# VectorE's place for the dense activations in the second graph layer of a four-layer graph network

## The chip, the cores and the metric

The program runs on one core of one Trainium2 chip. The metric is the device time of one execution in microseconds (us). The core has five engines, each with an instruction stream of its own that it works through in order: TensorE (PE; its weight loads are shown as PEld), VectorE (DVE), ScalarE (ACT), GpSimd (POOL) and SyncE (SP, which here only issues transfers). They meet through semaphores alone.

## What is computed

50000 nodes of 128 float32 features pass through four graph layers over 25000 edges sorted by destination. Each layer is added to its input, and every row is normalized:

```python
x = _layernorm(x + _L0_gnn_ref(...))      # gated messages, GRU, batch norm
x = _layernorm(x + _L1_gnn_ref(...))      # relu(agg @ W.T + b)
x = _layernorm(x + _L2_gnn_ref(...))      # the layer of this study
x = _layernorm(x + _L3_gnn_ref(...))      # three attention layers

def _L2_gnn_ref(h, edge_index, ln_gamma, ln_beta, W, b):
    hn = _layernorm(h, ln_gamma, ln_beta)
    msg_src = hn * inv_sqrt_out[:, None]
    agg = jax.ops.segment_sum(msg_src[src], dst, num_segments=n)
    message = agg * inv_sqrt_in[:, None]
    return jnp.concatenate([hn, message], axis=1) @ W.T + b
```

The first attention layer of `_L3_gnn_ref` begins with `elu(x @ (W1 + s1W) + ...)` on every node, and for nodes without edges that is its whole result.

## The kernel before

The function `layer2` does two things side by side. The edges are held as 128 partitions of 196 consecutive edges. They are handled in U = 98 units of two edges per partition. For a unit the kernel gathers the sources' rows (`got`), scales them into messages (`m`), sums them along each partition (`acc`, the walk, a running sum whose every unit needs the unit before), and for the "home rows", the destination nodes of these edges, computes the layer's full result (`y`, normalized to `x3`) and the next layer's product of it (class `Next`: transposed `ninT`, product `npN`, kept as `npre`). The other thing is dense: the class `Hidden` takes one group of 512 nodes per unit, four tiles of 128 rows, and computes the first attention layer's `elu` for rows that have no edge. `Hidden.product` multiplies a tile into one of two PSUM banks `hpP`, `Hidden.exp` on ScalarE takes the exponential from the bank into `he`, `Hidden.elu` on VectorE copies the 8 score columns into `hsd` (L1567) and writes `hh` = max(min(e, 1), x) from the bank (L1568), `Hidden.turn` transposes `hh` on TensorE and `Hidden.take` copies that out on ScalarE. A tile's bank is free for the tile two further on when L1568 has read it:

```python
pe.wait_ge(self.s_h, tile_upto(i, b, t) - len(banks))   # Hidden.product, len(banks) == 2
v.wait_ge(self.s_e, tile_upto(i, b, t))                 # Hidden.elu
```

The order of work is written out by hand, as a list of stages for each engine. The function `turns` goes through the units; in round t it calls each stage of the list, in the order of the list, for unit t minus the stage's lag. With AL = 4, VectorE's round t of `layer2` is: `weight` of unit t (L1815, the messages' degree factor; it waits for the gather), `elu` of tiles 0 and 1 of group t-3, `walk` of unit t-1 (L1823 and L1825; it waits for ScalarE's messages of that unit, made in the round before), `total` of unit t-3 (L1836 and L1840 make `y` from TensorE's `pY`, L1175 and L1179 its mean and variance), and `elu` of tiles 2 and 3 of group t-3. TensorE's and ScalarE's rounds are these, with the calls written short (half 0 is tiles 0 and 1, half 1 tiles 2 and 3); neither is edited:

```python
# TensorE (L1801)
[(A.product half 0, AL - 1), (turn, 1), (N.product 0, 6), (A.turn half 1, AL), (A.product half 1, AL - 1),
 (n_turn, 5), (product, 2), (N.product 1, 6), (A.turn half 0, AL - 1)]
# ScalarE
[(weigh, 0), (A.exp half 0, AL - 1), (A.take half 1, AL), (N.keep 0, 6), (take, 1), (A.exp half 1, AL - 1),
 (rows, 4), (N.take, 5), (N.keep 1, 6), (A.take half 0, AL - 1)]
```

TensorE's `turn` (L1774 and L1775) transposes the home rows and the sums, and waits for the walk of its unit (`s_walk`). GpSimd issues, in unit order, two gathers and then the four small operations of `scale`, which turn the mean and variance of the unit four back into scale and shift; each waits for `total`. SyncE issues nine transfers in a round, the first after the walk being L1723.

Of the kernel before, what the change touches and what calls it, by code (L numbers as in the profile page):

```python
# [21 lines left out]
RG = RING  # L22
# [7 lines left out]
U = T // 2  # L30
# [362 lines left out]
def turns(eng, count, ring, stages, step=None, per=0, start=0, tail=()):  # L393

    if start == count:
        return
    lags = max(lag for _, lag in stages)
    first, peel = start // ring, -(-lags // ring)  # L400

    def whole(i, k, edge):
        for f, lag in stages:
            back, slot = divmod(k - lag, ring)
            if not edge or start <= ring * (i + back) + slot < count:
                f(i + back, slot)

    for i in range(first, first + peel):
        for k in range(ring):
            whole(i, k, True)  # L410
    with eng.Fori(first + peel, count // ring) as i:
        if step:
            step.loop(i - (first + peel), int(per * ring))
        for k in range(ring):
            whole(i, k, False)
    if step:
        step.done(count // ring - first - peel)
    end = max([count + lags] + [at + 1 for at, _ in tail])
    for i in range(count // ring, -(-end // ring)):
        for k in range(ring):  # L420
            whole(i, k, True)
            for at, f in tail:
                if at == ring * i + k:
                    f()


def prime(eng, *sems):

    for s in sems:
        eng.sem_inc(s, RG)  # L430


def upto(i, k, before=0):

    return RG * i + (k + 1 + RG - before)
# [737 lines left out]
def moments(v, step, gate, st, mv, x, n):  # L1173
    for j in range(n):
        last = v.bn_stats(st[:, j, :], x[:, j, :])  # L1175
    step(last)
    v.sem_inc(gate, 1)
    for j in range(n):
        last = v.bn_aggr(mv[:, j, :], st[:, j, :])  # L1179
    return last  # L1180
# [25 lines left out]
AL = 4  # L1206
# [471 lines left out]
def layer2(nc, K):  # L1678
# [3 lines left out]
    with phase(nc) as (ctx, sems):  # L1682
# [3 lines left out]
        def ps(name, shape):  # L1686
            return ctx.enter_context(nc.psum_tensor("l2_" + name, shape, F32))
# [6 lines left out]
        A = Hidden(nc, K, 0, sb, ps, sem, [ps(f"hpP{j}", [P, 512]) for j in range(2)])  # L1694
# [16 lines left out]
        with nc.Block() as block:  # L1711
            accg, cg, x3g = slots(K["accd"][1]), homes_of(K["c"]), homes_of(K["rows"][0])

            @block.sync
            def _(sp):
                def load(i, k):
                    sp.wait_ge(s_y, upto(i, k, RG))
                    sp.dma_start(flat(home[:, k]), cg[RG * i + k]).then_inc(s_hold[k], 16)

                def store_acc(i, k):  # L1720
                    sp.wait_ge(s_walk, upto(i, k))
                    sp.sem_inc(s_spgate, 1)
                    sp.dma_start(accg[RG * i + k], flat(acc[:, k])).then_inc(s_accst[k], 16)  # L1723

                def store_x3(i, k):
                    sp.wait_ge(s_x3, upto(i, k))
                    sp.dma_start(x3g[RG * i + k], flat(x3[:, k])).then_inc(s_x3st[k], 16)

                A.free(sp)
                N.free(sp)  # L1730
                for s in (*s_accst, *s_x3st):
                    sp.sem_inc(s, 16)
                turns(sp, U, RG, [(load, 0), (store_acc, 1), (store_x3, 5), (lambda i, k: N.store(sp, i, k), 7),
                                  (lambda i, b: A.load(sp, i, b), AL - 3), (lambda i, b: A.store_h(sp, i, b), AL + 1),
                                  (lambda i, b: A.store_hT(sp, i, b), AL + 1)],
                      tail=[(U + 1, lambda: load(XI, XK)), (U + 9, lambda: store_x3(XI, XK)), (U + 11, lambda: N.store(sp, XI, XK))])
                A.landed(sp)
                N.landed(sp)
                for k in range(RG):
                    sp.wait_ge(s_x3st[k], 16 * (units(k) + 1 + int(k == XK)))  # L1740
# [67 lines left out]
            @block.vector  # L1808
            def _(v):
                step = Steps(v, s_v)  # L1810

                def weight(i, k):
                    v.wait_ge(s_got[k], 32 * i + 32)
                    v.wait_ge(s_walk, upto(i, k, RG))
                    v.tensor_tensor(m[:, k, :, D], got[:, k, :, D], K["isq_in"][:, bass.ds(2 * RG * i + 2 * k, 2)],  # L1815
                                    ALU.mult).then_inc(s_w, 1)

                def walk(i, k):
                    v.wait_ge(s_m, upto(i, k))
                    v.wait_ge(s_turn, upto(i, k, RG))  # L1820
                    v.wait_ge(s_accst[k], 16 * i + 16)
                    v.wait_ge(s_walk, upto(i, k, 1))
                    step(v.scalar_tensor_tensor(acc[:, k, 0, :], acc[:, (k - 1) % RG, 1, :],  # L1823
                                                K["cont"][:, bass.ds(2 * RG * i + 2 * k, 1)], m[:, k, 0, :], ALU.mult, ALU.add))
                    v.scalar_tensor_tensor(acc[:, k, 1, :], acc[:, k, 0, :], K["cont"][:, bass.ds(2 * RG * i + (2 * k + 1), 1)],  # L1825
                                           m[:, k, 1, :], ALU.mult, ALU.add).then_inc(s_walk, 1)

                def extra():
                    v.wait_ge(s_ext, 1)
                    v.tensor_copy(acc[:, XK, 0, :], pE[:, 0:W]).then_inc(s_walk, 1)  # L1830

                def total(i, k, n=2):
                    v.wait_ge(s_mm, upto(i, k))
                    v.wait_ge(s_x3, upto(i, k, RG))
                    for t in range(n):
                        last = v.scalar_tensor_tensor(y[:, k, t, :], K["rowb"][:, :], acc[:, k, t, D:W], pY[:, t * D:(t + 1) * D],  # L1836
                                                      ALU.mult, ALU.add)
                    step(last)
                    for t in range(n):
                        last = v.scalar_tensor_tensor(y[:, k, t, :], home[:, k, t, 0:D],  # L1840
                                                      K["irs2B"][:, bass.ds(2 * RG * i + (2 * k + t), 1)], y[:, k, t, :],
                                                      ALU.mult, ALU.add)
                    last.then_inc(s_y, 1)
                    v.wait_ge(s_y, upto(i, k))
                    moments(v, step, s_gate, st[:, k], mv[:, k], y[:, k], n).then_inc(s_mv, 1)

                step(v.memset(acc[:, RG - 1, 1, :], 0.0))
                prime(v, s_w, s_walk, s_y, s_mv)
                A.prime_v(v)
                turns(v, U, RG, [(weight, 0), (lambda i, b: A.elu(v, i, b, 0, (0, 1)), AL - 1), (walk, 1), (total, 3),  # L1850
                                 (lambda i, b: A.elu(v, i, b, 1, (0, 1)), AL - 1)], step, 3,
                      tail=[(U + 3, extra), (U + 6, lambda: total(XI, XK, 1))])

# [622 lines left out]
```

## Time and profile before

| what | value |
|---|---|
| median of 3 runs | 6764.5 us (6762.54 to 6764.67) |
| profiled execution: its own time, and the span of its core | 6766.35 us, 6764.4 us |
| TensorE's mean granted clock over the span | 0.862 of full speed |
| `layer2`'s stretch, from 2720 to 3700 us | 980 us, 14% of the span |
| busy in that stretch: PE, DVE, ACT, POOL | 739.61, 439.11, 536.45, 330.50 us |
| granted clock, DMA share and traffic in that stretch | 0.85, 0.63, 214 GB/s |

The profiled execution is 1.85 us longer than the median of the three runs. A full granted clock of TensorE is 2.4 GHz and is written 1.00; its other level, 1.2 GHz, is 0.50, and a number between is a mean over a stretch. The DMA share is the mean busy share of the core's 16 DMA engines. An idle engine is a cost only where something that sets the end waits for it.

### The profile page before, as it was taken

The page shows a single profiled execution, that of the slowest core. Times are in us where ns is not written, and L with a number is a line of the kernel's source. Part 1 is how long each engine was busy: PE and PEld are TensorE (multiplying, and loading weights), DVE is VectorE, ACT ScalarE, POOL GpSimd, SP SyncE. Part 2 cuts the span into 40 slices and gives each one's busy share as a digit, 9 for nine tenths or more (in the row PEclk, how much of TensorE's full clock was granted, in tenths as well). Part 3 has the DMA queues.
Part 4 walks back from the last instruction along what each step waited for, and adds up shares of the span by engine and source line. Part 5 has one row for each costly group of instructions (what it writes and reads, how often), then busy time and mean ns, then how long its engine had stood idle before and what let it go on. Part 6 is the DMA issues. An engine that isn't in the chain of part 4 may idle for free. (4 is left out here: it accounts for less than half of the span.)

```text
span 6764.4 us, 114499 instructions
## 1 busy us (share of the span) xinstructions
PE 4369.9 (65%) x20838; PEld 3184.2 (47%) x20838; DVE 3967.9 (59%) x13563; ACT 3527.3 (52%) x9054; POOL 4046.6 (60%) x4449
## 2 busy tenths in 40 slices
PE   1222229997436666677776979996658882067785
PEld 0111114453225555566665758885547772034443
DVE  4444435666768887444444456665467773087776
ACT  0111114445858888555555545554646662058887
POOL 2777777773566664333332746665736665747776
PEclk9999999998557777888888989998779996589998
DMA  5222226544966666566666869996659993034443
GB/s 197 44 44 44 44 41 121 126 132 153 284 178 206 207 209 204 186 214 216 218 218 209 293 221 349 353 355 221 195 173 320 318 317 96 9 98 132 132 132 98
DMA packets 789947, 1235.12 MB, mean 183 GB/s; under 512 B 254262, under 2 KB 398078, under 8 KB 788152
## 3 DMA queue, kind: packets, MB, share of 16 engines
q1 hardware_dynamic: 641608, 1015.13, 45.0%
q0 software_dynamic: 148208, 218.65, 14.1%
q14 instruction: 99, 0.81, 0.0%
q8 instruction: 32, 0.52, 0.0%
HBM read 580.93 MB, written 656.29 MB: 183 GB/s over the span
## 5 line engine op out<-in xcount | busy, mean ns | idle before, releaser
L486 POOL DMA_INDIRECT g_got<-rows,srcb x588 | 586.2, 997 | 559.1 <-DVE g_diff L2165 419.1
L486 POOL DMA_INDIRECT g_seen<-sd,srcb x588 | 566.2, 963 | 251.8 <-issue 191.8
L486 POOL DMA_INDIRECT g_got<-rows,hidx x588 | 589.4, 1002 | 179.2 <-issue 178.9
L2336 PE MATMUL g_pY<-g3w,g_dT 128*128 128x512 f32 (+1 forms) x1568 | 550.5, 506 | 0.0
L486 POOL DMA_INDIRECT l_got<-x,edge_idx x393 | 373.1, 949 | 243.2 <-DVE l_bu L1398 138.3
L640 PE MATMUL e_psT<-ident,e_acc 128*128 128x128 f32 x196 | 92.7, 473 | 627.7 <-DVE e_acc L595 627.7
L665 ACT ACTIVATE e_attv<-e_logit,batt 128x1 f32<-128x1 f32 x196 | 57.7, 294 | 755.8 <-DVE e_logit L582 755.8
L486 POOL DMA_INDIRECT e_xs<-in_x,e_slot x392 | 379.9, 969 | 119.4 <-issue 109.1
L1550 PE MATMUL g_bank<-g2d,g_hx 128*128 128x264 f32 x1568 | 408.6, 390 | 0.0
L2336 PEld LDWEIGHTS g_pY<-g3w,g_dT 128*128 128x128 f32 x1568 | 303.0, 198 | 219.4 <-issue 202.2
L640 PEld LDWEIGHTS e_psT<-ident,e_acc 128*128 128x128 f32 x196 | 35.7, 182 | 743.2 <-DVE e_acc L595 390.2
L2395 ACT ACTIVATE g_heads<-g_pY,g_s 128x128 f32<-128x128 f32 x1176 | 320.7, 383 | 100.8 <-PE g_pY L2336 100.2
L1185 POOL TENSOR_SCALAR l_shift<-l_mv 128x2 f32<-128x2 f32 (+1 forms) x99 | 22.1, 224 | 556.3 <-DVE l_mv L1179 556.3
L495 POOL DMA_INDIRECT agg<-e_res,e_oslot x196 | 317.9, 1622 | 59.8 <-issue 59.4
L2388 ACT COPY g_dT<-g_pT 128x512 f32<-128x512 f32 (+1 forms) x294 | 153.8, 523 | 367.5 <-PE g_pT L2320 361.7
L1567 DVE COPY l_hsd<-l_hpP 128x8 f32<-128x8 f32 x392 | 64.4, 164 | 463.9 <-ACT l_he L1558 463.3
L582 DVE CUSTOM_DVE_ANT_0 e_junk<-e_xs,att 128x256 f32<-128x256 f32 x196 | 83.4, 426 | 401.7 <-DMA e_xs<-in_x,e_slot 401.7
L1582 ACT COPY l_hhT<-l_hpT 128x512 f32<-128x512 f32 x196 | 115.1, 587 | 376.1 <-PE l_hpT L1575 371.3
L1935 PE MATMUL g_lpP<-g3d,g_lx 128*128 128x140 f32 x1568 | 310.4, 344 | 0.0
L1550 PEld LDWEIGHTS g_bank<-g2d,g_hx 128*128 128x128 f32 x1568 | 271.1, 192 | 53.5 <-issue 1.2
L2176 DVE TENSOR_REDUCE g_weighed<-g_heads 128x128 f32<-128x768 f32 x196 | 284.9, 1482 | 16.9 <-ACT g_heads L2395 15.8
L2320 PE MATMUL g_pT<-ident,g_diff 128*128 128x128 f32 x980 | 167.3, 286 | 192.6 <-DVE g_diff L2165 191.2
(514 smaller groups left out, 15258.1 us busy)
## 6 DMA issues: line engine op xcount, KB each, us to landing
g_pre<-home_pre SPq DMA_DIRECT2D x198, 264.0 KB
rows<-g_h SPq DMA_DIRECT2D x198, 256.0 KB
rows<-l_hh SPq DMA_DIRECT2D x98, 512.0 KB, 3.6
turned<-l_hhT SPq DMA_DIRECT2D x98, 512.0 KB, 4.4
g_hx<-turned SPq DMA_DIRECT2D x98, 512.0 KB
rows<-g_hh SPq DMA_DIRECT2D x98, 512.0 KB
turned<-g_hhT SPq DMA_DIRECT2D x98, 512.0 KB, 5.1
accd<-g_acc SPq DMA_DIRECT2D x196, 256.0 KB
```

The lines of the kernel that those rows point to most:

```text
L486: return pool.indirect_dma_start(dst, None, table, bass.IndirectOffsetOnAxis(idx, 0))
L495: return pool.indirect_dma_start(table, bass.IndirectOffsetOnAxis(idx, 0), src, None, compute_op=ALU.add)
L582: v.tensor_tensor_reduce(junk[:, k, :], xs[:, k, 0:2 * D], K["att"][:, :], 1.0, 0.0, ALU.mult, ALU.add, logit[:, k:k + 1]).then_inc(s_logi ...
L640: pe.transpose(psT[:, k % 2, 0:P], acc[:, k, 0:D], K["ident"][:, :]).then_inc(s_turn, 1)
L1550: last = pe.matmul(bank[:, 0:WIDE[self.n]], self.x[:, b, at:at + P], rhs, start=False, stop=(kb == self.kb - 1))
L1582: act.copy(self.hT[:, b, :, half * 2 * P:(half + 1) * 2 * P], self.pT[:, :, :]).then_inc(self.s_hT, 1)
L1935: last = pe.matmul(to, self.x[:, b, at:at + P], self.K["g3d"][:, kb, :], start=False, stop=(kb == 1), skip_group_check=True)
L2176: last = v.tensor_reduce(weighed[:, k % 2, t, :], heads[:, t].rearrange("p h c -> p c h"), AX.X, ALU.add)
L2320: last = pe.transpose(pT[:, (2 * kb + t) * P:(2 * kb + t + 1) * P], diff[:, k % 2, t, kb * D:(kb + 1) * D], K["ident"][:, :])
L2336: last = pe.matmul(to, dT[:, k % 2, kb, t * P:(t + 1) * P], rhs, start=(kb == 0), stop=(kb == KB - 1))
L2388: act.copy(dT[:, k % 2].rearrange("d b r -> d (b r)"), pT[:, 0:KB * 2 * P]).then_inc(s_dT, 1)
L2395: last = act.activation(heads[:, t, hd, :], pY[:, t, hd * C:(hd + 1) * C], ACT.Copy, scale=alpha[:, hd, bass.ds(2 * RG * i + (2 * k + t), 1)])
```

## The change

One line, the list of VectorE's stages in `layer2`. The `elu` of tiles 0 and 1 moves from second place to fourth, behind `walk` and `total`. No instruction's operands, no lag and no other engine's list is changed.

```diff
-                turns(v, U, RG, [(weight, 0), (lambda i, b: A.elu(v, i, b, 0, (0, 1)), AL - 1), (walk, 1), (total, 3),
+                turns(v, U, RG, [(weight, 0), (walk, 1), (total, 3), (lambda i, b: A.elu(v, i, b, 0, (0, 1)), AL - 1),
                                  (lambda i, b: A.elu(v, i, b, 1, (0, 1)), AL - 1)], step, 3,
                       tail=[(U + 3, extra), (U + 6, lambda: total(XI, XK, 1))])
```

First place: VectorE in the loop's body, from a round's `weight` (L1815) on. Before, the copy and the maximum of tiles 0 and 1 (`hsd`, `hh`) stand between it and the first row of the walk (`acc`); L1566, L1819 and L1823 REGISTER_ALU only compute addresses and waits.

```order
L1815 TENSOR_TENSOR l_m<-l_got,isq_in 128x2
L1566 REGISTER_ALU
L1567 COPY l_hsd<-l_hpP 128x8
L1568 SCALAR_TENSOR_TENSOR l_hh<-l_he,l_hpP 128x256
L1566 REGISTER_ALU
L1567 COPY l_hsd<-l_hpP 128x8
L1568 SCALAR_TENSOR_TENSOR l_hh<-l_he,l_hpP 128x256
L1819 REGISTER_ALU
L1823 REGISTER_ALU
L1823 SCALAR_TENSOR_TENSOR l_acc<-l_acc,cont,l_m 128x129
```

The same place in the changed kernel.

```order
L1815 TENSOR_TENSOR l_m<-l_got,isq_in 128x2
L1819 REGISTER_ALU
L1823 REGISTER_ALU
L1823 SCALAR_TENSOR_TENSOR l_acc<-l_acc,cont,l_m 128x129
L72 REGISTER_ALU
L1825 ISA
L1825 SCALAR_TENSOR_TENSOR l_acc<-l_acc,cont,l_m 128x129
L1836 SCALAR_TENSOR_TENSOR l_y<-rowb,l_acc,l_pY 128x128 x2
```

The walk now follows the weight directly. Second place: where the activations of tiles 0 and 1 have gone, shown on a round behind the loop, in which no address is computed. Before:

```order
L1815 TENSOR_TENSOR l_m<-l_got,isq_in 128x2
L1567 COPY l_hsd<-l_hpP 128x8
L1568 SCALAR_TENSOR_TENSOR l_hh<-l_he,l_hpP 128x256
L1567 COPY l_hsd<-l_hpP 128x8
L1568 SCALAR_TENSOR_TENSOR l_hh<-l_he,l_hpP 128x256
L1823 SCALAR_TENSOR_TENSOR l_acc<-l_acc,cont,l_m 128x129
L1825 SCALAR_TENSOR_TENSOR l_acc<-l_acc,cont,l_m 128x129
L1836 SCALAR_TENSOR_TENSOR l_y<-rowb,l_acc,l_pY 128x128 x2
L1840 SCALAR_TENSOR_TENSOR l_y<-l_home,irs2B,l_y 128x128 x2
L1175 BN_STATS l_st<-l_y 128x6 x2
L1179 BN_AGGR l_mv<-l_st 128x2 x2
```

And in the changed kernel:

```order
L1815 TENSOR_TENSOR l_m<-l_got,isq_in 128x2
L1823 SCALAR_TENSOR_TENSOR l_acc<-l_acc,cont,l_m 128x129
L1825 SCALAR_TENSOR_TENSOR l_acc<-l_acc,cont,l_m 128x129
L1836 SCALAR_TENSOR_TENSOR l_y<-rowb,l_acc,l_pY 128x128 x2
L1840 SCALAR_TENSOR_TENSOR l_y<-l_home,irs2B,l_y 128x128 x2
L1175 BN_STATS l_st<-l_y 128x6 x2
L1179 BN_AGGR l_mv<-l_st 128x2 x2
L1567 COPY l_hsd<-l_hpP 128x8
L1568 SCALAR_TENSOR_TENSOR l_hh<-l_he,l_hpP 128x256
```

Now all four copies and maxima of a group stand in a row at the round's end, and the two that moved are behind the walk's two rows and the eight of `total`. The orders of the other engines are the same in both kernels.

## Rows read from the trace of the kernel before

**Rows 1.** Waits from 2720 to 3700 us: who waited for whom, total, times, longest.
```profile
PE l_pT L1774 <- DVE l_acc L1825: 236.3, 98, 15.6
...
DVE l_m L1815 <- DMA l_got<-c,srcb: 11.3, 4, 4.8
...
DVE l_y L1836 <- PE l_pY L1784: 5.0, 1, 5.0
```

**Rows 2.** SyncE's own waits in that stretch.
```profile
SPq L1722 <- DVE l_acc L1825: 399.7, 98, 6.0
```

**Rows 3.** VectorE in order of time: start, duration, line, operation, idle before.
```profile
2763.90 0.35 DVE L1825 SCALAR_TENSOR_TENSOR l_acc<-l_acc,cont,l_m 128x129 f32<-128x129 f32 x1 [0.16 <-DVE l_acc L1823]
...
2772.21 0.35 DVE L1825 SCALAR_TENSOR_TENSOR l_acc<-l_acc,cont,l_m 128x129 f32<-128x129 f32 x1 [0.15 <-DVE l_acc L1823]
...
3206.84 0.17 DVE L1567 COPY l_hsd<-l_hpP 128x8 f32<-128x8 f32 x1 [2.67 <-ACT l_he L1558]
...
3207.65 0.35 DVE L1823 SCALAR_TENSOR_TENSOR l_acc<-l_acc,cont,l_m 128x129 f32<-128x129 f32 x1
...
3210.44 0.25 DVE L1179 BATCH_NORM_AGGREGATE l_mv<-l_st 128x2 f32<-128x6 f32 x2 [0.16 <-DVE l_st L1175]
...
3214.28 0.16 DVE L1815 TENSOR_TENSOR l_m<-l_got,isq_in 128x2 f32<-128x2 f32 x1 [0.20 <-issue]
...
3671.81 0.35 DVE L1825 SCALAR_TENSOR_TENSOR l_acc<-l_acc,cont,l_m 128x129 f32<-128x129 f32 x1
```

**Rows 4.** Windows: length, busy (count) of PE, PEld, DVE, ACT, POOL, clock, DMA share, GB/s.
```profile
2763.00:2772.00 9.00, 6.10 (x41) 4.97 (x41) 5.19 (x23) 5.24 (x14) 3.77 (x7) 1.00 0.73 240
2772.00:2782.00 10.00, 7.73 (x41) 6.30 (x41) 4.49 (x20) 5.40 (x14) 3.37 (x6) 0.83 0.63 202
3100.00:3300.00 200.00, 154.11 (x832) 122.14 (x831) 90.74 (x386) 109.14 (x280) 67.59 (x122) 0.84 0.64 215
...
4100.00:4600.00 500.00, 496.30 (x2825) 413.97 (x2824) 342.41 (x831) 288.32 (x665) 327.09 (x334) 1.00 1.02 355
5200.00:5300.00 100.00, 84.92 (x575) 74.97 (x574) 77.44 (x201) 64.38 (x142) 65.56 (x64) 0.97 0.98 323
```

**Rows 5.** TensorE in order of time, one round at full clock.
```profile
2764.31 0.33 PE L1774 MATMUL l_pT<-ident,l_home 128*128 128x128 f32 x1 [2.22 <-DVE l_acc L1825]
...
2765.80 0.28 PE L1546 MATMUL l_hpP<-bias_g,onesb 128*128 128x264 bf16 x1
...
2766.35 0.28 PE L1546 MATMUL l_hpP<-bias_g,onesb 128*128 128x264 bf16 x1
2766.47 0.61 PE L1550 MATMUL l_hpP<-g1d,l_hx 128*128 128x264 f32 x2
...
2769.13 0.28 PE L1546 MATMUL l_hpP<-bias_g,onesb 128*128 128x264 bf16 x1
```

**Rows 6.** ScalarE in order of time, the same round.
```profile
2766.00 0.59 ACT L1582 COPY l_hhT<-l_hpT 128x512 f32<-128x512 f32 x1 [3.09 <-PE l_hpT L1575]
...
2767.23 0.87 ACT L1558 ACTIVATE l_he<-l_hpP,neg 128x256 f32<-128x256 f32 x2
...
2770.40 0.83 ACT L1558 ACTIVATE l_he<-l_hpP,neg 128x256 f32<-128x256 f32 x2
```

**Rows 7.** SyncE in order of time, a round's first and last issue.
```profile
3208.73 0.33 SPq L1723 DMA_DIRECT2D accd<-l_acc  x1
3209.35 0.33 SPq L1727 DMA_DIRECT2D rows<-l_x  x1
...
3214.09 0.35 SPq L1718 DMA_DIRECT2D l_home<-c  x1
```

**Rows 8.** GpSimd in order of time, one round.
```profile
3210.79 0.22 POOL L1185 TENSOR_SCALAR l_shift<-l_mv 128x2 f32<-128x2 f32 x1 [5.86 <-DVE l_mv L1179]
...
3213.89 0.96 POOL L486 DMA_INDIRECT l_got<-c,srcb  x1 [0.30 <-issue]
```

**Rows 9.** The gathers `l_got` from 3100 to 3300 us: issue to landing.
```profile
DMA to landing us min/median/max: 3.4/3.9/4.3
```

## The prediction

> **What bounds the kernel now.** Only the stretch of `layer2` can move, since no other phase is edited. I read the windows first [rows 4]: from 3100 to 3300 us TensorE is busy 77% of the time, ScalarE 55%, VectorE 45%, GpSimd 34%, the DMA engines 64%, and TensorE's clock is 0.84. Nothing is full, so waits set the pace. The list of waits [rows 1] has one that TensorE alone suffers in every round: its transposes of the walk's sums wait for L1825 98 times, 236.3 us, 2.41 us a round. SyncE's queue waits for the same instruction, 399.7 us or 4.08 us a round [rows 2]. The gathers hardly count (11.3 us in 4 waits) and neither does `pY` for `total` (5.0 us, once). The walk's own inputs, messages made a round earlier, are there long before; what stands ahead of it is the activation of tiles 0 and 1, whose copy begins only when ScalarE's exponential is done, after 2.67 us of idling [rows 3].
>
> So one loop sets the round: TensorE's product of tiles 0 and 1, ScalarE's exponential, VectorE's activation, the walk, TensorE's transposes, and the rest of TensorE's list up to the next product. At full clock the rest takes 4.82 us (2764.31 to 2769.13) [rows 5], and the way from the product's start to the walk's end 3.43 us (2769.13 to 2772.21 + 0.35): together 8.3, which is the distance of the walks at 2763.90 and 2772.21 [rows 3]. That was a round at clock 1.00; the next window has 0.83 [rows 4]. From the seventh walk, 2772.21, to the 98th, 3671.81, there are 91 rounds in 899.6 us: 9.886 us each. The 1.6 us above 8.3 are TensorE's work at the lower of its two levels, 1.2 GHz.
>
> **What the change does to a round.** No instruction is added or removed, and no transfer: VectorE's work stays at 3.85 us from the first copy to the variance (3206.84 to 3210.69) [rows 3], two more activations at 0.81 (3206.84 to 3207.65) and the weight's 0.2, 4.9 us. The walk now follows the previous group's last activation, so it no longer waits for this round's product and exponential. TensorE's 2.41 us of wait go; SyncE's first transfer starts earlier too. The moved activation is late by walk and `total`, 3207.65 to 3210.69, 3.04 us. Who waits for that is the product of tiles 2 and 3, which needs the banks of tiles 0 and 1. I work out every loop that is left, at full clock:
>
> TensorE alone: the 4.82 us and two tiles at 0.55 (2765.80 to 2766.35), 5.93 us [rows 5]. ScalarE alone: from its copy at 2766.00 to the end of the exponentials at 2771.23, 5.2 us [rows 6]. SyncE alone: 3208.73 to 3214.09 for eight transfers and about 0.6, the distance of the first two rows, for the ninth, 6.0 us [rows 7]. VectorE's bank loop: last activation's end, weight 0.2, walk and `total` 3.04, one tile's activation 0.41, the two products 0.55 and 0.73 (2766.35 to 2767.08), an exponential 0.43 (half of 0.87), an activation 0.41, four hand-overs at about 0.05: 6.0 us. A loop over two rounds is a little longer, because ScalarE copies the transposes out before it takes the second pair's exponentials: TensorE's 5.93, from the end of those transposes (2765.80) to the exponentials' end (2768.10) 2.30, activation 0.46, 3.24 and 0.46 again, 12.4 us or 6.2 us a round. `total` also waits for TensorE's product of its unit: `total` 2.2 of the 3.04, activation 0.4, and at most TensorE's 3.33 from the second pair's product to the next round (2765.80 to 2769.13), under 6.0 us. The DMA engines: 0.64 of 9.886 us is 6.3 us of packets in a round.
>
> So nothing allows less than 6.3, and five bounds lie between 5.9 and 6.3. Loops that close do not all run at their limit; for what is lost I take the DMA share that such a round would reach. Two later stretches hold 1.02 and 0.98 with 355 and 323 GB/s [rows 4]; I take 0.93, since this stage has fewer transfers under way at a time than it has waits, and get 6.3 / 0.93 = 6.8 us. That value is chosen; its bounds are 6.3 and the 7.5 of the first rival. The saving is 91 x (9.886 - 6.8) = 281 us. The first rounds and the tail, about 10 rounds with parts of the lists missing, I cost at nothing; they could give some 5 us. Against the profiled execution, 6766.35 - 281 = 6485; it lies 1.85 above the median of the runs, so 6484 for the runs.
>
> **The clock.** The lower level came back in each round behind TensorE's wait: where TensorE is 99% busy the clock is 1.00, at 85% it is 0.97, and here at 77% it is 0.84; but the round of 2763 to 2772 was only 68% busy and had 1.00 [rows 4]. With 5.93 of 6.8 us TensorE would be 87% busy, so I take full clock; the one opposite row is why a rival stands below. The Trainium skill (TensorE: Matmul & The Clock Gate, section HAM oscillation) describes such a loop: a wait in each pass sends the array back to the slow level in each pass, and a denser loop keeps it at full clock. By that page 6.8 us stands; if it did not hold here, TensorE would bring the 7.5 us of the first rival.
>
> **The rivals.** First, the clock stays mixed. TensorE's round without the wait is then 9.886 - 2.41 = 7.5 us, and only the wait is won: 91 x 2.41 = 219 us, 6546. For it speaks that 0.83 from 2772 to 2782 us means a third of that window at 1.2 GHz behind a single wait, and that 0.4 to 0.9 us of wait for the banks remain in a round of 6.8; against it the denser stretches.
>
> Second, the transfers become late. At a share of 0.93 a gather may take longer than its 3.9 us to landing [rows 9]. The loop through it spans two rounds: `total`'s end, GpSimd from 3210.79 to its second gather at 3213.89, 3.1 us [rows 8], landing 3.9, weight, walk and `total` 3.24, 10.3 us or 5.2 a round. It binds beyond a landing of 3.9 + 2 x (6.8 - 5.2) = 7.1 us; at twice today's 3.9 a round is 7.1 us, at 9 us 7.7, which gives 91 x 2.2 = 200 us, 6565. The same holds for the home rows' loads.
>
> Third, the wait only changes its name: TensorE stands at the product of tiles 2 and 3 as long as it stood at the transposes. That needs the bank loop to be 9.9 us, where I find 6.0; no row shows the missing 3.9. 6764.
>
> Fourth, slower: the gather's landing decides alone. VectorE's first instruction waits for it, and behind it now stand the walk, `total` and all four activations. For a round longer than 9.886 us the landing must exceed 3.9 + 2 x (9.886 - 5.2) = 13.3 us; at 14 us a round is 10.25, 91 x 0.36 = 33 us more, 6797. In the stretches at 0.98 to 1.02 the traffic still flows at 323 to 355 GB/s, so I see no reason for such a landing.
>
> **How the numbers follow.** The forecast, rounds of 6.5 to 7.1 us, 6457 to 6511, gets 0.58; the mixed clock (7.3 to 7.9, 6529 to 6584) 0.18; late transfers short of that (7.1 to 7.7) 0.15; a gain with another sum, below 6.5 or above 7.9 us, 0.04; the unchanged pace 0.02; slower 0.03. The range goes from 6.3 us a round with the 5 us of the ends (6435) to 7.9 (6584), and leaves out about 0.1. A measurement of this kernel can tell about 0.2%, 13.5 us, from no change; every case but the last two is far beyond it. Faster 0.95, same 0.02, slower 0.03.
>
> **What would show it.** Right: L1774's wait for L1825 falls from 236 us to under 20; a new wait of TensorE for `hh` (L1568) at L1546, 0.3 to 0.9 us a round; the walks 6.5 to 7.1 us apart; clock at 0.97 or more and the DMA share above 0.88 in the stretch; the phases before and behind as long as now. Wrong by the first rival: the clock still at 0.85 and matmuls of 128x264 at twice their short duration in every round. Wrong by the second: L1815 waits for `l_got` in most rounds, with landings above 7 us. Wrong by the third: TensorE's wait for L1568 at 2 us a round or more.

## The result and the profile after

The changed kernel takes 6442.9 us (median of 4 runs, 6433.94 to 6445.6) against 6764.6 us before: a ratio of 0.952, 95% interval 0.9504 to 0.9537, 322 us less. The forecast was 6484 us, range 6435 to 6584. The profiled execution is the fastest of the four, 6433.94 us; its span is 6431.9 us.

The list of waits of the changed kernel, for the same part of the program (2720 to 3400 us; columns as in [rows 1]):

```profile
DVE l_hsd L1567 <- ACT l_he L1558: 125.4, 100, 4.8
...
PE l_hpP L1546 <- DVE l_hh L1568: 32.9, 94, 1.7
...
PE l_pT L1774 <- DVE l_acc L1825: 17.1, 2, 15.6
...
DVE l_m L1815 <- DMA l_got<-c,srcb: 10.7, 4, 4.9
```

TensorE's wait for the walk, 236.3 us in 98 times before [rows 1], is down to 2 times at the stretch's ends. In its place stands a small one that hardly existed (0.3 us, once, before): TensorE waits 94 times, 0.35 us each, for the activation that frees a bank (`hh`) before it multiplies tiles 2 and 3. SyncE's list, same kernel and stretch:

```profile
SPq L1722 <- DVE l_acc L1825: 23.3, 9, 5.2
```

This wait was 399.7 us before [rows 2]. SyncE, too, now waits for almost nothing: from 2900 to 3200 us its waits come to 5.7 us. The windows of the changed kernel (columns as in [rows 4]), the first at the place of the window that had 68% and full clock before:

```profile
2763.00:2772.00 9.00, 8.02 (x56) 6.42 (x55) 5.45 (x24) 7.38 (x19) 4.91 (x11) 1.00 0.89 278
2900.00:3200.00 300.00, 285.37 (x1934) 235.35 (x1933) 211.79 (x895) 256.50 (x661) 158.68 (x284) 1.00 1.00 335
```

TensorE 95% busy, clock 1.00 and not 0.84, DMA share 1.00 and not 0.64, 335 and not 215 GB/s. The two lines below are L1825 over the whole run from the views of that line, first the changed kernel's, then the unchanged one's (times, durations in ns, first and last start):

```profile
L1825 DVE SCALAR_TENSOR_TENSOR l_acc<-l_acc,cont,l_m x98: 352/353/357, 2729.2 to 3339.8; 128x129 f32<-128x129 f32 x98
```

```profile
L1825 DVE SCALAR_TENSOR_TENSOR l_acc<-l_acc,cont,l_m x98: 352/353/355, 2733.2 to 3671.8; 128x129 f32<-128x129 f32 x98
```

The 97 distances between walks take 610.6 us and took 938.6, 328 us less; the mean distance is 6.295 us and was 9.676. (These means over all 97 hold the short first rounds too; they are the measure for every kernel below.) The gain lies here: of the 332.5 us between the two profiled executions' spans, 328 are in these distances, and 4.0 are there already when the first walk starts (2733.2 and 2729.2 us), though nothing ahead of it was edited. VectorE in order of time, changed kernel:

```profile
3009.26 0.35 DVE L1825 SCALAR_TENSOR_TENSOR l_acc<-l_acc,cont,l_m 128x129 f32<-128x129 f32 x1 [0.15 <-DVE l_acc L1823]
...
3015.47 0.35 DVE L1825 SCALAR_TENSOR_TENSOR l_acc<-l_acc,cont,l_m 128x129 f32<-128x129 f32 x1 [0.15 <-DVE l_acc L1823]
...
3021.25 0.16 DVE L1815 TENSOR_TENSOR l_m<-l_got,isq_in 128x2 f32<-128x2 f32 x1 [0.16 <-issue]
3021.79 0.35 DVE L1823 SCALAR_TENSOR_TENSOR l_acc<-l_acc,cont,l_m 128x129 f32<-128x129 f32 x1 [0.38 <-issue]
3022.30 0.35 DVE L1825 SCALAR_TENSOR_TENSOR l_acc<-l_acc,cont,l_m 128x129 f32<-128x129 f32 x1 [0.15 <-DVE l_acc L1823]
```

A plain round is 6.21 us (3009.26 to 3015.47). Every fourth one, where VectorE's loop branches back, is 6.83 us (3015.47 to 3022.30), with 0.16 and 0.38 us in which VectorE waits for nothing that the profile shows. Three at 6.21 or 6.23 and one at 6.83 make 6.37, which is the distance from the seventh walk (2760.25) to the 98th (3339.80) over 91.

### The profile page after: what moved, and what is told of

It reads as the page before. It is cut to its first block and busy times, and to the rows that moved or that the text cites. A ratio compares the mean times of both kernels' runs of the same rounds, so it can differ in the third digit from the quotient of the medians.

```text
span 6431.9 us, 114430 instructions
## 1 busy us (share of the span) xinstructions
PE 4232.4 (66%) x20838; PEld 3092.7 (48%) x20838; DVE 3971.9 (62%) x13563; ACT 3524.8 (55%) x9054; POOL 4047.9 (63%) x4449
## 5 line engine op out<-in xcount | busy, mean ns | idle before, releaser
L1935 PEld LDWEIGHTS g_lpP<-g3d,g_lx 128*128 128x128 f32 x1568 | 268.0, 235 | 9.3
L2165 DVE TENSOR_TENSOR g_diff<-g_got 128x512 f32<-128x512 f32 (+1 forms) x294 | 176.3, 600 | 152.2 <-DMA g_got<-rows,hidx 149.1
L486 POOL DMA_INDIRECT l_got<-c,srcb x196 | 198.8, 1014 | 91.4 <-issue 46.1
```

Source lines behind the costliest of these rows:

```text
L486: return pool.indirect_dma_start(dst, None, table, bass.IndirectOffsetOnAxis(idx, 0))
L1935: last = pe.matmul(to, self.x[:, b, at:at + P], self.K["g3d"][:, kb, :], start=False, stop=(kb == 1), skip_group_check=True)
L2165: v.tensor_tensor(flat(diff[:, k % 2]), flat(got[:, k % 2, 0]), flat(got[:, k % 2, 1]), ALU.subtract).then_inc(s_diff, 1)
```

## The experiments

Each ratio is taken to the kernel before, run on the same chip beside it. The runs were made in three sets. On chip 14 (total_first, walk_first, after_slim, before_filler) the kernel before takes 6786.5 us, on chip 13 (after_again, walk_first_slim, walk_first_early, after_unroll) 6781.3, on chip 4 (total_last, before_slim, walk_first_early_slim) 6777.5; so ratios are compared, not times. "Round" is the mean distance of the walks in the profiled execution. Clock and DMA share are read from windows of 200 to 600 us between 2900 and 3500 us. The table gathers all; below, the reasons.

| kernel | median us | ratio, 95% interval | round us | clock and DMA share |
|---|---|---|---|---|
| before | 6764.6 | 1 | 9.68 | 0.84, 0.64 |
| the change, first measured | 6442.9 | 0.952, 0.9504 to 0.9537 | 6.30 | 1.00, 1.00 |
| after_again | 6462.2 | 0.9526, 0.9512 to 0.9541 | 6.33 | 1.00, 0.99 |
| total_first | 6787.1 | 1.0007, 0.9997 to 1.0017 | 9.72 | 0.84, 0.67 |
| walk_first | 6468.2 | 0.953, 0.9514 to 0.9546 | 6.39 | 1.00, 0.98 |
| total_last | 6818.1 | 1.0061, 1.0045 to 1.0078 | 10.01 | 0.83, 0.66 |
| before_filler | 6650.4 | 0.9797, 0.9781 to 0.9814 | 8.27 | 1.00, 0.76 |
| before_slim | 6777.2 | 1.0001, 0.9991 to 1.001 | 9.67 | 0.84, 0.59 |
| after_slim | 6448.9 | 0.9507, 0.9491 to 0.9523 | 6.29 | 1.00, 0.91 |
| walk_first_slim | 6433.4 | 0.9483, 0.9469 to 0.9498 | 6.10 | 1.00, 0.94 |
| walk_first_early | 6472.7 | 0.9542, 0.9527 to 0.9556 | 6.42 | 1.00, 0.97 |
| walk_first_early_slim | 6420.8 | 0.9472, 0.9456 to 0.9488 | 6.01 | 1.00, 0.95 |
| after_unroll | 6451.7 | 0.9515, 0.9502 to 0.9528 | 6.29 | 1.00, 0.99 |

The change itself was measured once more, in the set on chip 13, as after_again:

> The changed kernel itself, on the same chip and beside the same runs of the kernel before as the others here. Every theory: the ratio measured first, 0.952, within 0.2%.

It gave 0.9526, within the first measurement's interval, so the ratio carries over. (The kernel before beside it was that of its own set; the other two sets had their own.)

**The two halves of the move.** The change takes the activation of tiles 0 and 1 behind two stages. total_first puts it behind `total` alone, walk_first behind `walk` alone.

```diff
 # total_first, against the kernel before
-[(weight, 0), (elu half 0, AL - 1), (walk, 1), (total, 3), (elu half 1, AL - 1)]    # written short, as below
+[(weight, 0), (total, 3), (elu half 0, AL - 1), (walk, 1), (elu half 1, AL - 1)]
 # walk_first, against the kernel before
+[(weight, 0), (walk, 1), (elu half 0, AL - 1), (total, 3), (elu half 1, AL - 1)]
```

> VectorE's order is weight, total, activation of tiles 0 and 1, walk, activation of tiles 2 and 3: total moves into VectorE's idle time, the walk still stands behind the activation. If the walk's place is the whole cause, TensorE waits for L1825 in every round as before and the round stays near 9.9 us: 6764 within 0.5%. Rival: that total stood ahead of the next activation mattered too, and moving it alone gives some of the 322 us: under 6700.

Nothing moved: TensorE still waits for L1825 98 times, 239.6 us. The walk's place is what the kernel before lost by, and VectorE's idle time in front of the activation was not worth filling.

> VectorE's order is weight, walk, activation of tiles 0 and 1, total, activation of tiles 2 and 3: the change with total left where it was. Theory A, VectorE's bank loop sets the changed kernel's round (6.22 us and 0.62 more in every fourth round, behind VectorE's loop branch): the moved activation is then late by the walk alone, 0.8 us and not 3.0, TensorE's wait for hh at L1546 (82 us in the changed kernel) falls under 20 us, and a round comes to 5.95 to 6.25 us, 91 x 0.1 to 0.4 = 10 to 38 us less than the changed kernel: 6405 to 6433. Theory B, the DMA engines at a share of 1.00 set the round: the same 6.37 us and 6443, within 0.2% of the changed kernel, whatever VectorE's order. Both: far below 6764.

The walk's move alone gives all of the gain but no more: 0.953, not the 0.948 or less of theory A. The waits of walk_first from 2720 to 3420 us say why:

```profile
DVE l_m L1815 <- DMA l_got<-c,srcb: 62.8, 77, 4.9
PE l_pT L1774 <- DVE l_acc L1825: 51.7, 60, 15.6
```

TensorE's wait for `hh` is gone, as theory A said, but `weight` now waits for the gathers in 77 of 98 rounds. GpSimd issues the next gathers behind `scale`, and `scale` behind `total`, which is one activation pair later in the round than in the change. So `total` ahead of the activation, the half that gives nothing alone, keeps the gathers in time. Theory A missed a loop that the prediction had priced, at 5.2 us, with a landing of 3.9 us; under this traffic a gather takes 4.8. With that landing and the activation pair's 0.8 us the loop comes to (10.3 + 0.9 + 0.8) / 2 = 6.0 us, and the round is 6.39: the gathers are not all of it. SyncE, which waits for 0.8 us in 300 in this run, is the other part, as the runs below show.

**How late may total be?**

```diff
 # total_last, against the kernel before
+[(weight, 0), (walk, 1), (elu half 0, AL - 1), (elu half 1, AL - 1), (total, 3)]
```

> VectorE's order weight, walk, activations of tiles 0 and 1, activations of tiles 2 and 3, total: the walk first as in the change, total at the very end. The loop through the gathers, from the end of total to the end of total two rounds on, is then 0.1 to GpSimd, 1.7 for scale, 1.5 to the second gather's start, 4.8 to its landing under load, 0.2 weight, 0.8 walk, 1.65 activations and 2.3 total, 13.0 us or 6.5 a round, and VectorE's loop branch in every fourth round comes on top: 6.5 to 6.8 us, a ratio of 0.954 to 0.959, with weight waiting for l_got in most rounds. If total's place did not matter as long as the walk is first, 0.952 to 0.953 like the others. If late transfers fed on each other under load, as the rival that ends slower had it, far above 0.96.

A miss, and the most instructive one: slower than the kernel before, by 0.6%, though the walk stands first. Not the gathers, but another edge does it, as total_last's waits from 2720 to 3800 us show:

```profile
PE l_pY L1781 <- DVE l_y L1840: 268.1, 97, 3.0
```

TensorE's `product` of unit t-2 writes `pY`, one bank, which `total` of unit t-3 must have read (`pe.wait_ge(s_y, upto(i, k, 1))`). With `total` behind all four activations, and the last pair of these behind TensorE's own product of tiles 2 and 3 and ScalarE's exponentials, TensorE stands still 2.8 us a round: the wait that the change removed comes back in another place, and the low clock with it (0.83). No expectation of mine had this edge.

**What the clock is worth.** Sixteen matmuls without a reader, put where TensorE waits:

```diff
 # before_filler, against the kernel before: TensorE
+def filler(i, k):
+    for _ in range(16):
+        pe.matmul(spare[:, 0:WIDE[0]], K["onesb"][:, :], K["bias_g1"][:, :], start=True, stop=True)
-[(A.product half 0, AL - 1), (turn, 1), ...
+[(A.product half 0, AL - 1), (filler, AL - 1), (turn, 1), ...
```

> The kernel before, with 16 bf16 matmuls of 128x264 into a spare bank put between TensorE's product of tiles 0 and 1 and its transposes of the walk's sums, where it waits 2.41 us; at full clock they take 16 x 0.11 = 1.8 us and fit into the wait, their results are used by nobody. If the lower clock behind the wait costs the 1.6 us of a round that I read from 9.89 against 8.31, the clock goes to 0.97 or more, the round to 8.3 us and the time to 6764 - 91 x 1.58 = 6620. If the clock is a companion and costs nothing, 6764 within 0.3%; if the filler only delays TensorE at 1.2 GHz (16 x 0.22 = 3.5 us), slower: up to 6764 + 91 x 1.1 = 6864.

A window of before_filler, columns as in [rows 4]:

```profile
2900.00:3500.00 600.00, 564.11 (x4076) 466.91 (x4076) 314.38 (x1358) 374.54 (x1004) 241.87 (x429) 1.00 0.76 255
```

The clock is 1.00, the round 8.27 us, the time 136 us less (6786.5 to 6650.4) with more work than before. The loop through the walk is untouched; only the rate of TensorE's work on it changed. Of the change's 9.68 to 6.33 us a round, 1.40 are then the clock's; the other 1.95 are left for the wait, by subtraction.

**Is the DMA engines' share of 1.00 a bound?** In the kernels called slim a round has 0.23 of 2.13 MB less to move. They leave out most of the dense input from the fifth group on and compute those rows from the first groups' inputs, so their results are wrong and only their times are used. after_slim is the change with this edit, before_slim the kernel before with it.

```diff
 # Hidden.load, first attention layer only
-sp.dma_start(self.x[:, b], self.K["turned"][self.n][RG * i + b]).then_inc(self.s_ld[b], 16)
+part = slice(0, self.kb * GROUP) if self.n or (isinstance(i, int) and i == 0) else slice(0, 64)
+sp.dma_start(self.x[:, b, part], self.K["turned"][self.n][RG * i + b][:, part]).then_inc(self.s_ld[b], 16)
```

> The changed kernel with less traffic: from the fifth group on only 64 of 512 columns of hx are loaded, so the dense rows of later groups are computed from the first groups' inputs; 0.23 of 2.13 MB of a round go, all instructions stay. Theory A, VectorE's bank loop: the round stays at 6.37 us, 6443 within 0.2%, and the DMA share falls to about 0.9. Theory B, the DMA engines: the round falls towards 6.0 us, where TensorE and SyncE are full, 91 x 0.3 = 27 to 35 us less: about 6412.

> The kernel before with the loads of hx cut to 64 of 512 columns from the fifth group on (the dense rows of later groups come from the first groups' inputs). Its DMA share is 0.64, so less traffic should give nothing: 1.000 within 0.2%. If transfers had a hidden part in TensorE's wait there, faster by over 0.3%.

Both unmoved: the slimmed change's round is 6.29 us at a share of 0.91, the same as with full traffic. So the change is not bound by the DMA engines even at 1.00; The waits of after_slim from 2900 to 3200 us show what is left when the traffic is lighter: TensorE's wait for the bank, in every round, while SyncE now has time to spare (lines of this kernel are one higher).

```profile
PE l_hpP L1547 <- DVE l_hh L1569: 15.6, 47, 0.8
```

```profile
SPq L1723 <- DVE l_acc L1826: 34.1, 47, 1.0
```

So the loop through VectorE and the banks sets the round. For the other order it is different:

> VectorE's order weight, walk, activation of tiles 0 and 1, total, activation of tiles 2 and 3, and the loads of hx cut to 64 of 512 columns from the fifth group on (the dense rows of later groups come from the first groups' inputs). With this order and full loads, weight waited for the gathers 38 times in 300 us (28.3 us), because total, and with it GpSimd's next gathers, comes later in the round, and the DMA share was 0.98. If a gather's time to landing under load decides, it shortens with less traffic, the waits for l_got fall under 10 us in 300, and a round falls from 6.39 us to 6.0 to 6.25: a ratio of 0.945 to 0.950. If the order alone decides, the time stays at that of walk_first, 0.953.

Here less traffic gives 0.3 us a round (6.39 to 6.10), and most of the waits for `l_got` are gone (5.2 us in 300, after 28.6): a gather lands in 3.5 us and not in 4.8. Set beside after_slim it shows something more. The two have the same traffic and differ only in VectorE's order, and the round falls from 6.29 to 6.10 us: it is VectorE's order that holds the slimmed change at 6.29.

**Can both be had?** walk_first without the gathers' delay:

```diff
 # walk_first_early, against walk_first: GpSimd
-                    if g >= RG:
-                        scale(g - RG)
+                    if g > RG:
+                        scale(g - RG - 1)
 # ... and the units left over behind the loop, from U - RG - 1 on
```

> VectorE's order weight, walk, activation of tiles 0 and 1, total, activation of tiles 2 and 3, and GpSimd takes scale for the unit five back instead of four, so that a unit's two gathers no longer stand behind the total of the round in which they are issued. If the gathers' place behind total is what walk_first lost by, the waits for l_got vanish, both of the two bounds found so far (gathers, VectorE's bank loop) are gone, and TensorE's 5.93 us, SyncE's 6.0 and the DMA engines' 6.3 are left: a round of 6.1 to 6.35 us, ratio 0.945 to 0.951. If DMA share 1.00 was a bound all along: 6.3 us or more, 0.951 to 0.953, the changed kernel's time.

A miss: 6.42 us and 0.9542. The waits for `l_got` are gone as expected, but for four at the start, and the waits of walk_first_early from 2720 to 3420 us have a next one. SyncE in order of time shows where it comes from:

```profile
PE l_pT L1774 <- DMA l_home<-c: 19.5, 33, 1.1
```

```profile
3004.34 0.35 SPq L1718 DMA_DIRECT2D l_home<-c  x1
...
3006.53 0.94 SPq L1632 DMA_DIRECT2D home_pre<-l_npre  x1
...
3009.97 0.97 SPq L1534 DMA_DIRECT2D turned<-l_hhT  x1
3011.19 0.38 SPq L1718 DMA_DIRECT2D l_home<-c  x1
```

SyncE goes through its nine issues without a wait and needs 6.85 us for this round (3004.34 to 3011.19), since two issues take 0.94 and 0.97 us. Its list of waits from 2900 to 3200 us is empty, and there the rounds are 6.53 us: SyncE's rows add up to 4.2 us of issues in a round, with 2.3 us between them. In the kernel before the nine issues take 3.5 us. So SyncE sets this kernel's pace, and TensorE waits for home rows that were asked for late. (The profile puts only 19.5 us of TensorE's idle time down to them, while weight loads of the same line wait 71.5 us with no releaser shown; that these wait for the home rows too is likely, and not shown.)

> VectorE's order weight, walk, activation of tiles 0 and 1, total, activation of tiles 2 and 3; GpSimd takes scale for the unit five back; and the loads of hx are cut to 64 of 512 columns from the fifth group on (the dense rows of later groups come from the first groups' inputs). With full loads this order came to 6.42 us a round with TensorE waiting for the home rows' loads, at a DMA share of 0.97. If the DMA engines' and SyncE's queue made those loads late, they come in time now and what is left is TensorE's 5.93 us and SyncE's 6.0: a round of 5.95 to 6.1 us, a ratio of 0.945 to 0.949. If SyncE's order of issue makes them late whatever the traffic, 6.3 us or more and 0.951 to 0.954.

With less traffic the same order runs at 6.01 us a round and the waits for home rows are gone: the traffic, not the order of issue, made the loads late. It does so through SyncE, whose nine issues now take 3.7 us and not 4.2, and which still waits for nothing from 2900 to 3200 us. TensorE's own 5.93 us lie just below. This kernel leaves work out and is no candidate.

**The loop branch.** after_unroll is the change with VectorE's 23 loop bodies written out (`turns(..., bodies=23)` in `layer2`, one pass of the hardware loop instead of 23).

> The changed kernel with VectorE's loop of 23 bodies of four rounds written out as straight code in layer2 (the same instructions in the same order, no branch back in between). In the changed kernel three rounds of four take 6.22 us and the one that holds the branch 6.84. If VectorE's loop branch costs that because VectorE's bank loop sets the pace, every round takes 6.22 us and the time falls by 22 x 0.62 = 13.6 us, 0.2%. If another engine's branch costs it, nothing changes; if straight code has to be fetched at a DMA share of 1.00 and comes late, slower.

The round with the branch is gone, but not 13.6 us. The median is 10.5 us under after_again's, while the intervals of the ratios, 0.9502 to 0.9528 and 0.9512 to 0.9541, overlap; in the profiled executions the round is 6.29 against 6.33 us. In its trace TensorE now waits for `l_home` 13 times in 300 us (7.0 us) and seldom for `hh`. So the pace of 6.22 us is not held either: home rows that come late take what the branch gave back, and again SyncE is the full one, with 2.3 us of waits in those 300. Of the 10.1 us between the two profiled executions 3.8 lie in the distances of the walks and 3.4 ahead of the first walk, where nothing was edited; so about 4 us is what the traces put down to the edit. The intervals don't tell even that from nothing. No version here with all its work beats the change clearly, and none has a mean round under 6.29 us.

## Why the prediction was right, point by point

**The wait and its owner**: right. TensorE waited for the walk because the walk stood behind an activation; total_first and walk_first show that the walk's place alone made the difference.

**The clock**: right, and now measured apart. Read from one round at full clock, 1.6 us a round (8.3 against 9.89); before_filler gives 1.40 us in the mean over all rounds, and 1.5 from the seventh walk on (8.39 against 9.89), where the 1.6 was read. The rival of the mixed clock did not come: 1.00 in every window of the changed kernel's steady part. The one opposite row, 68% busy at full clock, warned of nothing. The Trainium skill (TensorE: Matmul & The Clock Gate, section HAM oscillation) had it that a denser loop stays at the full level, and these traces agree: 0.84 with 2.4 us of waiting a round, 1.00 with 0.35.

**The loops that are left**: nearly right. The longest loop through the engines was put at 6.2 us and a plain round measured 6.21; TensorE's new wait for `hh` was put at 0.3 to 0.9 us a round and measured 0.35. Three things were missed. VectorE's loop branch lies on this loop and adds 0.62 us in every fourth round, 0.155 in the mean. And the list of loops lacked the edge from `total` to TensorE's next product into `pY`; it is harmless in the change's order and ruled in total_last's. And SyncE's 6.0 us were read at a DMA share of 0.64: in the changed kernel its nine issues take 4.1 us and not 3.5, so its own round is about 6.25 us (6.37 less 0.12 of waits), and 6.5 in walk_first_early, where it sets the pace.

**The size**: the step that was off is the DMA share. I took 0.93, "since this stage has fewer transfers under way at a time than it has waits", 6.8 us. The changed kernel holds 1.00, its round from the seventh walk on is 6.37 us, and 91 x (9.886 - 6.37) = 320 us instead of 281. After_slim says more: the share was not the term at all. At 0.91 the round is the same, so the sum should have gone by the 6.2 us of the loop over two rounds and the branch, with the DMA engines' 6.3 beside it as a bound that did not bind. The first six distances, costed at nothing or "some 5 us", gave another 8 us (39.0 to 31.0).

The outcome must not be taken for a hit in size. The round of 6.37 us is below the 6.5 to 7.1 us that were named as the sign of being right, which had 0.58; it falls under "a gain with another sum", which had 0.04. The time, 6442.9 us, is 8 us above the range's lower end of 6435 (6433, had the 1.85 us been taken off there as in the forecast). The path was foreseen, the size was not: the gain of 322 us is 15% more than the 281.

**The rivals**: late transfers did not come in the change (a landing of 4.5 us, in the row of the gathers below, where 7.1 were needed), but their mechanism did in walk_first, with 77 waits. The changed kernel's gathers from 2900 to 3200 us:

```profile
DMA to landing us min/median/max: 4.0/4.5/5.7
```

"The wait only changes its name" did not come either, and is what total_last does, at another instruction than I had named. The slower case stayed a calculation: in the two profiles of the change no gather took more than 5.8 us, and in no profile of this study more than 6.5 (total_first).

## What to carry to other kernels

In an order written by hand, look for the instruction that a whole engine waits for, and at what stands ahead of it on its engine without feeding it. Then list every loop that the new order closes, the buffers' as well as the data's (here a bank freed by an activation, a bank freed by `total`, a gather issued behind `total`): `total` one place later than in the change cost nothing that the intervals can tell (0.953 against 0.952), and `total` at the end cost all of the gain and more (1.006). The order with `total` ahead of the walk, and both ahead of the activations, was not tried. When several bounds lie within a few per cent of each other, take away one at a time, and expect the next one close behind: here VectorE's bank loop, the gathers, SyncE's issues and TensorE itself lay between 5.9 and 6.5 us.

## What the hardware showed that I had not expected

The DMA engines held a share of 1.00 at 335 GB/s with nine direct transfers and two gathers a round, and a gather's landing rose only from 3.9 to 4.5 us; VectorE's walk (353 ns, L1825) and ScalarE's exponential (479 ns, L1558) took as long as before. What did get longer are SyncE's issues. From 3100 to 3300 us of the kernel before, L1632 always took 0.33 us; in the changed kernel most still do, but some up to 1.10. L1534 went from 0.78 to 0.90 us and L1723 from 0.33 to 0.53 in the middle of their values. The DMA share alone does not say how long: in after_slim, at 0.91, L1534's transfer is issued in 0.61 us, less than before.

TensorE's mean clock over a whole run says little. In the changed kernel's profile it is 0.805 and in after_again's, the same program measured later, 0.875, and the first of the four runs of the change, at 0.805, was not slower than the third, at 0.879 (6433.94 and 6445.6 us). The difference lies in the first 680 us, first the changed kernel, then after_again (columns as in [rows 4]):

```profile
0.00:680.00 680.00, 164.47 (x525) 88.29 (x525) 282.37 (x1207) 73.87 (x376) 449.43 (x391) 0.58 0.34 82
```

```profile
0.00:680.00 680.00, 164.87 (x525) 88.17 (x525) 282.41 (x1207) 74.06 (x376) 449.59 (x392) 1.00 0.35 82
```

TensorE is only 24% busy there, and its busy time is the same in both. So are its matmuls one by one; this row of TensorE's groups from 0 to 680 us reads alike in both profiles (busy time and mean ns behind the bar):

```profile
L649 PE MATMUL e_count<-e_oh_hi,e_oh_lo 128*128 128x392 f16 x125 | 66.8, 534 | 0.0
```

So 0.58 or 1.00 is here no sign of slower work; why the recorded clock differs stays open. In `layer2` the recorded clock and the work do go together: in the kernel before, a 128x264 matmul of L1546 takes 0.43 us behind the wait (at 3101.88 us) and 0.28 later in the same round (at 3106.11), and the lower clock was worth 136 us.
